# Pairs of channels side by side in the product banks, new spacing of side work, MLP pieces behind the transposes

## The chip, the cores and the metric

One core of a Trainium2 chip runs the whole program. The metric is the device time of one execution in microseconds. The kernel before took 25044.88 us (median of three, 25042.19 to 25059.74).

## The reference, cut to what matters

The input is 8 images of 56 x 56 pixels with 256 channels. Layer 0 is a transformer block with window attention: each image is cut into 7 x 7 windows of 64 pixels, every window picks the four windows that are nearest by the product of their mean query and key, and attends to these in 8 heads; a 5 x 5 depthwise convolution of the values (lepe) is added, then an output projection, then an MLP with Gelu. Layer 1 is a Mamba block over the pixels in raster order:

```
x = gelu(dwconv3x3(layernorm(src) @ w_in + b_in) + conv_b)      # 512 channels
dt_raw, B, C = split(x @ w_x)                                    # 16, 64, 64
dt = softplus(dt_raw @ w_dt + dt_bias);  A = -exp(A_log)
h = exp(dt*A) * h + (dt*x) * B;  y = sum_n(h * C) + x * D        # step by step over 3136 pixels
out = src + layernorm(y) @ w_out + b_out
```

The state h has 512 channels x 64 entries per image.

## The kernel before, in words

Five phases follow each other: qkv, routing, attention (phase_attention), the scan (phase_scan) and the output. The change touches the third and the fourth.

**Attention.** A strip is one row of seven windows of one image; there are 56. For window i of strip g TensorE runs score(i), then transpose_probs(i - 1), then attend(i - 1). Between them stand pieces of the tail of strip g - 1: project_out, transpose_xn, mlp_up, mlp_down, project_in (L876 to L912). VectorE takes the row maximum, lepe taps, the division by the row sum (divide) and the output; ScalarE takes the exponentials of window i (L942), then copies the transposed probabilities of window i - 1 out of PSUM (take_probs, L951), in that order, then Gelus. SP loads k_sel and v_sel of each window, each after register reads of the window's index.

**Scan.** A token row is one image row of all 8 images, 56 pixels each; there are 56 rows. A row has NDG = 16 units of GD = 32 channels, a unit has NJ = 8 tiles, a tile is 14 pixels (TS) of four images: 128 partitions hold 64 state entries of two images (a pair), and HP = 2 pairs lie in a tile. Per tile j of unit u, with K the tile's running number:

- `outer` (L1608): four bf16 matmuls make the products (dt*x)*B, two per pair, each 7 pixels x 32 channels. Pair i has a PSUM bank of its own, wB_ps[:, j % 2, i]; in it a channel has 15 slots (SL = TS + 1): slot 0 for the state with which it starts, then 14 pixels. A matmul writes pixel by pixel, so that neighbouring columns of its output lie 15 elements apart. Before pair i of tile K it waits until 2K + i - 3 single scans are done.
- `seed` (L1737, ScalarE) writes the last state of the tile two before (from hs, or from carry for the first two tiles) to the slots 0.
- `scan` (L1550, VectorE): two tensor_tensor_scan of 480 elements, one per pair, decay dA times state plus product, from PSUM into hs, a ring of four tiles.
- `spread` (TensorE) lays dt of the next unit over all partitions, two fills per tile in two buffers; `decay` (ScalarE) makes four exponentials of it into dA. At a unit's first tile decay waits until the last unit's scans are done, as they read that buffer.
- `contract` (TensorE, every other tile) multiplies hs by C; ScalarE copies the result (take_fan), GpSimd masks and folds it, SP stores y. GpSimd also keeps the last state of a unit (keep_carry) for the next row.

TensorE's order in a tile is outer, spread, contract, row_steps; ScalarE's is seed, decay, take_fan, row_steps.

**Side work.** The row two ahead is prepared piece by piece beside the tiles. A piece has a place in a table of steps: s is the tile's number in the row (0 to 127). The constants of L1181 say where each stage stands: CONV the steps per channel group of the convolution, of which there are four, each with three taps on TensorE; then the evacuations and the Gelu of 1792 elements; LOW and BC the matmuls for dt_raw, B and C; TURN the transposes of B; then from QUART on four quarters of QLEN steps, one per 128 channels. A quarter is a matmul (dtp), then on ScalarE abs, relu, exp, ln (the softplus), the casts dts0, dts1 into bf16 parts, and xs0, xs1; on GpSimd the sums and rests between; on TensorE the transposes xt; on VectorE one subtraction (x_rest, L1580). The offset o in a quarter says which tile has it. Exponential, Gelu and logarithm each need another table set on ScalarE, and the load of one has a row of its own. A piece waits for the semaphores of the pieces ahead of it, and whatever is queued behind it on its engine waits too. Rows 0 to 53 have such side work beside them; the last two have none.

SP issues per unit: load_x (seven transfers into x_diag for the next unit, held until TensorE is done with the last unit), load_steps, and in certain units load_bc, halo loads, store_x, store_xg, store_c, store_b (18 transfers), store_steps (six), and last store_y.

Of the kernel before, what the change touches and what calls it, by code (L numbers as in the profile page):

```python
# [9 lines left out]
ALU = mybir.AluOpType  # L10
# [385 lines left out]
def phase_attention(nc, x, QT, KT, VT, VN, IDX, lepe_w, lepe_b, wo_w, wo_b, ln2_g, ln2_b, w1, b1, w2, b2,  # L396
                    l1_g, l1_b, w_in, b_in, X2, XI):
    with ExitStack() as ctx:
# [385 lines left out]
        def _(pe):  # L784
# [91 lines left out]
            def strip(g, u, tail, tail_end):  # L876
                for i in range(NWIN):
# [3 lines left out]
                    if i > 0 and tail:  # L881
                        if i == 1:
                            project_out(g - 1)
                        if i == 2:
                            transpose_xn(g - 1, 1)
                        if i == 3:
                            mlp_up(g - 1, 2, 4)
                        if i == 4:
                            mlp_up(g - 1, 6, 8)
                        if i == 5:  # L890
                            mlp_down(g - 1, 1)
                        if i == 6:
                            mlp_down(g - 1, 3)
                    if i > 0:
                        transpose_probs(g, u, i - 1)
                    elif tail:
                        transpose_probs(g - 1, 1 - u, NWIN - 1)
                    if i == 2 and tail:
                        mlp_up(g - 1, 0, 1)
                    if i == 3 and tail:  # L900
                        mlp_up(g - 1, 4, 5)
                    if i == 0 and tail_end:
# [132 lines left out]
def phase_scan(nc, a, XI, CD, XG, DTR, XR, BR, CTR, Y):  # L1035
    with ExitStack() as ctx:
# [14 lines left out]
        RING = 4  # L1051

# [7 lines left out]
        dA = [sb(f"dA{v}", [P, NST, PAIRS_B, GD, SL]) for v in range(2)]  # L1060
# [5 lines left out]
        hs = sb("hs", [P, RING, HP, GD, SL])  # L1066
# [30 lines left out]
        wB_ps = ps("wB_ps", [P, 2, HP, 512])  # L1097
# [80 lines left out]
        def by_dve(n, step):  # L1178
            return len(BY_DVE) * n + BY_DVE.index(step) + 1

        CONV, LOW, BC, TURN, QUART, QLEN = 16, 60, 65, 72, 76, 12  # L1181
# [3 lines left out]
                                                                                NST * PAIRS_B * TAU])  # L1185

# [22 lines left out]
        def _(sp):  # L1209
# [89 lines left out]

            def row_of_tokens(y, v, more, ahead, further):  # L1300
                after, newer, newest = y + 1, y + 2, y + 3
                for u in range(NDG):
# [3 lines left out]
                    if u == 1 and more:  # L1306
                        load_bc(after, 1 - v)
                    if u + 1 < NDG or more:
# [3 lines left out]
                        wait(sp, seeded, NJ * unit)  # L1312
# [6 lines left out]
                    if ahead and u in (1, 3, 5):  # L1319
                        load_halo(newer, (u + 1) // 2)  # L1320
# [871 lines left out]
```

## Time and profile before

| | |
|---|---|
| median of three runs | 25044.88 us |
| the profiled execution | 25044.08 us, its span 25042.3 us |
| TensorE busy, share of the span | 20929.7 us, 84% |
| VectorE | 19911.2 us, 80% |
| ScalarE | 17085.7 us, 68% |
| GpSimd | 9754.7 us, 39% |
| mean granted clock of TensorE | 0.933 |

The shares mix phases. In 40 slices of the span VectorE stands at 4 to 6 tenths in the first ten and at 8 to 9 in the scan; ScalarE at 3 to 4, then 8. The first scan starts at 6520.3 us, the last at 23552.7 us. How to read the rows below: PE is TensorE's matmuls, PEld its weight loads, DVE VectorE, ACT ScalarE, POOL GpSimd, SPq SyncE's queue; a group of instructions gives busy time, mean duration, and the idle time of the engine just before them with what ended it. In a time line, equal instructions in a row are one line with their count, and a start less the start before is the pace; the duration of one matmul has its way through the array in it.

### The profile page before, as it was taken

Reading aid. Unit: us, or ns where it says so; the run is one execution under the profiler, and the core shown is the slowest. Engines: PE = TensorE matmul, PEld = TensorE weight load, DVE = VectorE, ACT = ScalarE, POOL = GpSimd, SP = SyncE. Lnnn points to the kernel's source line nnn. Section 1 sums busy time; section 2 is a strip of 40 time slices with the busy share of each in tenths; the row PEclk is TensorE's granted clock in tenths of the full one; section 3 lists DMA queues with packets and bytes.
Section 4 is the critical chain, followed back from the end, with each engine's and each line's share of the span. In section 5 each row is a group of like instructions: output and inputs, shape, how many; then the busy total and the mean of one; then the engine's idle time right before and its main releaser. Section 6 shows DMA issues by size and latency. Waiting matters only on the chain. (4 is left out here: it accounts for less than half of the span.)

```text
span 25042.3 us, 562231 instructions
## 1 busy us (share of the span) xinstructions
PE 20929.7 (84%) x141828; PEld 10594.3 (42%) x141828; DVE 19911.2 (80%) x24115; ACT 17085.7 (68%) x48102; POOL 9754.7 (39%) x22607
## 2 busy tenths in 40 slices
PE   8777777776688888888888888888888888888877
PEld 5455555554233333333333333333333333333444
DVE  4566666665599998999998989899999999999733
ACT  3343443443688888888888888888888888888521
POOL 0000000001455555555555555555555555555311
PEclk9888888888899999999999999999999999999988
DMA  4322222222222222222222222222222222222233
GB/s 149 108 74 72 73 73 72 73 73 63 54 51 51 51 51 51 51 52 50 51 51 50 51 50 51 50 52 51 52 52 51 52 51 52 51 51 45 56 106 100
DMA packets 4264333, 1545.17 MB, mean 62 GB/s; under 512 B 3422705, under 2 KB 4064882, under 8 KB 4260995
## 3 DMA queue, kind: packets, MB, share of 16 engines
q1 hardware_dynamic: 4260995, 1507.12, 27.3%
q8 instruction: 1307, 21.41, 0.4%
q14 instruction: 2031, 16.64, 0.2%
HBM read 996.62 MB, written 509.55 MB: 60 GB/s over the span
## 5 line engine op out<-in xcount | busy, mean ns | idle before, releaser
L1560 DVE TENSOR_TENSOR_SCAN s_hs<-s_dA,s_wB_ps 128x480 f32<-128x480 f32 x14336 | 15341.6, 1134 | 1589.9 <-ACT s_wB_ps L1747 1389.4
L1757 ACT ACTIVATE s_dA<-s_dt_ps,s_A_sb 128x224 f32<-128x224 f32 x28672 | 10583.1, 473 | 643.0 <-DVE s_hs L1560 616.6
L1621 PE MATMUL s_wB_ps<-s_x_diag,s_b_rows 126*128 126x224 bf16 x28672 | 7142.6, 396 | 471.5 <-DVE s_hs L1560 411.4
L1634 PE MATMUL s_dt_ps<-s_dt_rows,s_pick 72*128 72x448 bf16 x14336 | 4761.5, 382 | 1605.0 <-ACT s_dA L1757 1540.0
L1409 POOL TENSOR_TENSOR s_own<-s_fan,s_mask 128x224 f32<-128x224 f32 x3584 | 2244.8, 626 | 6668.9 <-ACT s_fan L1769 6658.0
L1621 PEld LDWEIGHTS s_wB_ps<-s_x_diag,s_b_rows 126*128 126x128 bf16 x28672 | 2751.4, 115 | 4527.7 <-DVE s_hs L1560 2673.4
L1647 PE MATMUL s_fan_ps<-s_hs,s_c_cols 128*32 128x224 f32 x57344 | 3792.3, 381 | 2.7 <-DVE s_hs L1560 2.7
L1634 PEld LDWEIGHTS s_dt_ps<-s_dt_rows,s_pick 72*128 72x128 bf16 x14336 | 1786.3, 125 | 3995.8 <-ACT s_dA L1757 3483.4
L1747 ACT ACTIVATE s_wB_ps<-s_hs 128x64 f32<-128x64 f32 x5376 | 1625.3, 302 | 1530.9 <-PE s_wB_ps L1621 1519.3
L1647 PEld LDWEIGHTS s_fan_ps<-s_hs,s_c_cols 128*32 128x32 f32 x57344 | 1736.9, 111 | 1352.7 <-issue 816.7
L942 ACT ACTIVATE b_probs<-b_scores,b_neg_max 128x256 f32<-128x256 f32 x1568 | 720.7, 472 | 2045.9 <-DVE b_neg_max L699 2045.9
L687 DVE SCALAR_TENSOR_TENSOR b_lepe<-b_v_halo,b_lepe_k,b_lepe 128x432 f32<-128x432 f32 (+2 forms) x2688 | 1607.6, 669 | 0.0
L1413 POOL TENSOR_TENSOR s_three<-s_own 128x96 f32<-128x96 f32 x3584 | 1310.2, 366 | 281.1
L1769 ACT ACTIVATE s_fan<-s_fan_ps 128x224 f32<-128x224 f32 x3584 | 1364.6, 381 | 4.0 <-PE s_fan_ps L1647 4.0
L661 POOL TENSOR_TENSOR b_rstd<-b_var_eps,b_half 112x4 f32<-112x4 f32 x56 | 57.0, 1017 | 3203.0 <-DVE b_var_eps L98 3203.0
L696 DVE TENSOR_REDUCE b_row_max<-b_scores 128x4 f32<-128x1024 f32 x392 | 479.0, 1222 | 1009.4 <-PE b_scores L796 1008.2
L796 PE MATMUL b_scores<-b_k_sel,b_q_blk 128*128 128x256 f32 x3136 | 928.2, 446 | 327.6 <-DMA b_k_sel<-KT 220.6
L1421 POOL TENSOR_TENSOR s_two<-s_three,s_own 128x32 f32<-128x32 f32 x3584 | 1042.7, 291 | 0.0
L1425 POOL TENSOR_TENSOR s_y_sb<-s_two 128x32 f32<-128x32 f32 x3584 | 896.6, 250 | 315.3 <-POOL s_two L1421 67.2
L860 PE MATMUL b_tail_ps<-b_w_sb,b_hid 128*112 128x256 f32 x3584 | 868.3, 398 | 98.4 <-ACT b_hid L969 98.4
L1420 POOL TENSOR_TENSOR s_two<-s_three 128x32 f32<-128x32 f32 x3584 | 859.8, 240 | 151.3
L796 PEld LDWEIGHTS b_scores<-b_k_sel,b_q_blk 128*128 128x128 f32 x3136 | 666.6, 221 | 528.7 <-issue 417.6
(194 smaller groups left out, 20965.5 us busy)
## 6 DMA issues: line engine op xcount, KB each, us to landing
s_x_diag<-XR SPq DMA_DIRECT2D x6272, 36.0 KB
s_x_halo<-XI SPq DMA_DIRECT2D x672, 224.0 KB, 3.9
b_k_sel<-KT SPq DMA_DIRECT2D x1568, 64.0 KB, 1.9
b_v_sel<-VN SPq DMA_DIRECT2D x1568, 64.0 KB, 2.2
DTR<-s_dts SPq DMA_DIRECT2D x1344, 56.0 KB
XR<-s_xs SPq DMA_DIRECT2D x2352, 32.0 KB, 1.9
s_dt_rows<-DTR SPq DMA_DIRECT2D x896, 84.0 KB
Y<-s_y_sb SPq DMA_DIRECT2D x896, 64.0 KB, 2.2
```

Source lines behind the costliest of these rows:

```text
L687: step = nc.vector.scalar_tensor_tensor(grid, src, tap, grid, ALU.mult, ALU.add)
L796: last = nc.tensor.matmul(scores[:, j // 2, (j % 2) * NKEY:(j % 2 + 1) * NKEY], q_blk[u][:, i, j // 2, 2 * (j % 2):2 * (j % 2) + 2, :], k_ ...
L1409: nc.gpsimd.tensor_tensor(own[:, :, :], fan[st % 2][:, :, :], mask[:, :].rearrange("p (d t) -> p d t", d=1).broadcast_to([P, GD, TAU]), AL ...
L1413: nc.gpsimd.tensor_tensor(three[:, :, :], own[:, :, 0:3], own[:, :, 3:6], ALU.add).then_inc(folded, 1)
L1421: nc.gpsimd.tensor_tensor(two[:, 1, :], three[:, :, 2], own[:, :, 6], ALU.add).then_inc(folded, 1)
L1560: nc.vector.tensor_tensor_scan(hs[:, j % RING, i, :, :].rearrange("p d t -> p (d t)"), dA[u % 2][:, st, HP * half + i, :, :].rearrange("p ...
L1621: last = nc.tensor.matmul(by_time[:, 1 + TAU * g:1 + TAU * g + TAU, :], b_rows[v][:, (NG * st + g) * PAIRS_B + p, :], x_diag[u % 2][:, :, ...
L1634: nc.tensor.matmul(dt_ps[:, f % 2, 0:T].rearrange("p (d n) -> p d n", d=2), pick[:, 2 * f // QD, :], dt_rows[v][:, d:d + 2, :], start=True ...
L1647: last = nc.tensor.matmul(fan_ps[32 * p:32 * p + 32, 0:GD * TAU], c_cols[v][:, NST * p + st, g, :, :].rearrange("k h t -> k (h t)"), hs[:, ...
L1747: nc.scalar.activation(start, state, ACT.Copy).then_inc(seeded, 1)
L1757: step = nc.scalar.activation(dA[u % 2][:, :, :, d, 1:SL].rearrange("n s p t -> n p s t"), dt_ps[:, f % 2, i * T // 2:(i + 1) * T // 2].re ...
L1769: nc.scalar.activation(fan[st % 2][:, :, :].rearrange("p d t -> p (d t)"), fan_ps[:, 0:GD * TAU], ACT.Copy).then_inc(fan_taken, 1)
```

## The change

1. Attention: in windows 1, 4, 5 and 6 the piece on TensorE (project_out, mlp_up(6, 8), mlp_down(1), mlp_down(3)) goes from ahead of transpose_probs to between it and attend. Windows 2 and 3 are as they were.
2. Scan, layout: the two banks of a tile are one stretch of 960 elements around the border between them. Within a pair's 480, the channels 2m and 2m + 1 lie side by side at each pixel: element (m, t, q) with q the channel's parity. dA and hs get a dimension for the parity. The two scans of a tile are now one per parity over both pairs, reading PSUM with a step of two. `outer` waits once per tile for both scans of the tile two before; scanned and wB_ready count tiles, not halves. Seed, decay, keep_carry, contract follow the layout.
3. Scan, timetable: the constants and offsets below, the three taps of a group in three successive tiles instead of every fourth, abs and relu in two tiles, xs2 at o = 15 of its own quarter.
4. SP: halo loads, load_bc and stores in other units; x in five parts; two waits are for wB_ready instead of seeded. place_c on GpSimd goes from unit 8 to 10.

The diff, changed lines only (dA's memset, and the views of hs used at the start for A_log and pick, follow the new shapes and are left out):

```diff
@@ -878,27 +878,26 @@
-    if i > 0 and tail:
-        if i == 1:
-            project_out(g - 1)
-        if i == 2:
-            transpose_xn(g - 1, 1)
-        if i == 3:
-            mlp_up(g - 1, 2, 4)
-        if i == 4:
-            mlp_up(g - 1, 6, 8)
-        if i == 5:
-            mlp_down(g - 1, 1)
-        if i == 6:
-            mlp_down(g - 1, 3)
+    if i == 2 and tail:
+        transpose_xn(g - 1, 1)
+    if i == 3 and tail:
+        mlp_up(g - 1, 2, 4)
+    if i == 1 and tail:
+        project_out(g - 1)
+    if i == 4 and tail:
+        mlp_up(g - 1, 6, 8)
+    if i == 5 and tail:
+        mlp_down(g - 1, 1)
+    if i == 6 and tail:
+        mlp_down(g - 1, 3)
@@ -1057,13 +1057,13 @@
-    dA = [sb(f"dA{v}", [P, NST, PAIRS_B, GD, SL]) for v in range(2)]
+    dA = [sb(f"dA{v}", [P, NST, 2, PAIRS_B, GD // 2, SL]) for v in range(2)]
-    hs = sb("hs", [P, RING, HP, GD, SL])
+    hs = sb("hs", [P, RING, 2, HP, GD // 2, SL])
@@ -1178,11 +1178,20 @@
-    CONV, LOW, BC, TURN, QUART, QLEN = 16, 60, 65, 72, 76, 12
+    CONV, LOW, BC, TURN, QUART, QLEN = 9, 37, 43, 50, 55, 17
+    def products(j):
+        whole = wB_ps[:, j % 2, :, :].rearrange("p b n -> p (b n)")
+        return whole[:, BANK - GD * SL:BANK + GD * SL]
+    def product_slots(j, b):
+        return products(j)[:, b * GD * SL:(b + 1) * GD * SL].rearrange("p (m t q) -> p t m q", t=SL, q=2)
@@ -1270,7 +1279,7 @@
-    wait(sp, seeded, TILES * (y - 1) + 1 if not isinstance(y, int) or y > 0 else 0)
+    wait(sp, wB_ready, TILES * (y - 1) + 1 if not isinstance(y, int) or y > 0 else 0)
@@ -1297,37 +1306,39 @@
+    PARTS = (0, 2, 5, 8, 11, 14)
-            if u == 1 and more:
+            if u == 7 and more:
-                wait(sp, seeded, NJ * unit)
+                wait(sp, wB_ready, NJ * unit)
-            if ahead and u in (1, 3, 5):
-                load_halo(newer, (u + 1) // 2)
-            if more and 2 <= u < 9:
-                store_x(after, 2 * (u - 2), 2 * (u - 1))
+            if ahead and u < DT - 1:
+                load_halo(newer, u + 1)
+            if more and 2 <= u < 7:
+                store_x(after, PARTS[u - 2], PARTS[u - 1])
+            if ahead and u == 5:
+                store_xg(newer)
+            if ahead and u == 6:
+                store_c(newer)
-                store_xg(newer)
-            if ahead and u == 9:
-                store_c(newer)
-            if ahead and u == 10:
-            if ahead and u in (11, 12, 14):
-                store_steps(newer, (11, 12, 14).index(u))
+            if ahead and u in (9, 11, 13):
+                store_steps(newer, (9, 11, 13).index(u))
@@ -1396,9 +1407,10 @@
-    pool.wait_ge(scanned, 2 * NJ * (NDG * y + u) + 2 * j + 2)
-    nc.gpsimd.tensor_tensor(carry[:, u, half, :, :], hs[:, j % RING, :, :, TS],
-                            ones[:, 0:HP * GD].rearrange("p (b d) -> p b d", b=HP), ALU.mult
+    pool.wait_ge(scanned, NJ * (NDG * y + u) + j + 1)
+    nc.gpsimd.tensor_tensor(carry[:, u, half, :, :].rearrange("p b (m q) -> p q b m", q=2),
+                            hs[:, j % RING, :, :, :, TS],
+                            ones[:, 0:HP * GD].rearrange("p (q b m) -> p q b m", q=2, b=HP), ALU.mult
@@ -1448,14 +1460,14 @@
-    if s == QUART:
+    if s == QUART + 1:
-    if t < DT and o == 3:
+    if t < DT and o == 4:
@@ -1465,12 +1477,12 @@
-    if t < DT and o == 4:
+    if t < DT and o == 6:
-    if t < DT and o == 5:
+    if t < DT and o == 7:
@@ -1482,16 +1494,16 @@
-    if t < DT and o == 7:
+    if t < DT and o == 9:
-    if t < DT and o == 9:
+    if t < DT and o == 11:
-    if t > 0 and o == 0:
-        pool.wait_ge(row_act, by_act(n, f"xs1{t - 1}"))
-        part = xs[2][:, :, (t - 1) * P:t * P]
-        nc.gpsimd.tensor_tensor(part, x_rest[:, :, :], xs[1][:, :, (t - 1) * P:t * P], ALU.subtract
+    if t < DT and o == 15:
+        pool.wait_ge(row_act, by_act(n, f"xs1{t}"))
+        part = xs[2][:, :, t * P:(t + 1) * P]
+        nc.gpsimd.tensor_tensor(part, x_rest[:, :, :], xs[1][:, :, t * P:(t + 1) * P], ALU.subtract
@@ -1501,7 +1513,7 @@
-    if u == NDG // 2 and j < 2 * NG and more:
+    if u == 10 and j < 2 * NG and more:
@@ -1552,15 +1564,16 @@
-    dve.wait_ge(wB_ready, 2 * K + 2)
+    dve.wait_ge(wB_ready, K + 1)
-    for i in range(HP):
-        nc.vector.tensor_tensor_scan(
-            hs[:, j % RING, i, :, :].rearrange("p d t -> p (d t)"),
-            dA[u % 2][:, st, HP * half + i, :, :].rearrange("p d t -> p (d t)"),
-            wB_ps[:, j % 2, i, 0:GD * SL], 0.0, ALU.mult, ALU.add).then_inc(scanned, 1)
+    for q in range(2):
+        last = nc.vector.tensor_tensor_scan(
+            hs[:, j % RING, q, :, :, :].rearrange("p b m t -> p (b m t)"),
+            dA[u % 2][:, st, q, HP * half:HP * half + HP, :, :].rearrange("p b m t -> p (b m t)"),
+            products(j).rearrange("p (n q) -> p q n", q=2)[:, q, :], 0.0, ALU.mult, ALU.add)
+    last.then_inc(scanned, 1)
@@ -1571,7 +1584,7 @@
-    if 0 <= t < DT and o == 10:
+    if 0 <= t < DT and o == 13:
@@ -1613,16 +1626,15 @@
+    wait(pe, scanned, K - 1)
-        wait(pe, scanned, 2 * K + i - 3)
-        by_time = wB_ps[:, j % 2, i, 0:GD * SL].rearrange("p (d t) -> p t d", t=SL)
-            last = nc.tensor.matmul(by_time[:, 1 + TAU * g:1 + TAU * g + TAU, :],
-                                    b_rows[v][:, (NG * st + g) * PAIRS_B + p, :],
-                                    x_diag[u % 2][:, :, NG * st + g, p, :],
-                                    start=g == 0, stop=g == NG - 1, skip_group_check=True)
-        last.then_inc(wB_ready, 1)
+            last = nc.tensor.matmul(product_slots(j, i)[:, 1 + TAU * g:1 + TAU * g + TAU, :, :],
+                             b_rows[v][:, (NG * st + g) * PAIRS_B + p, :],
+                             x_diag[u % 2][:, :, NG * st + g, p, :].rearrange("k t (m q) -> k t m q", q=2),
+                             start=g == 0, stop=g == NG - 1, skip_group_check=True)
+    last.then_inc(wB_ready, 1)
@@ -1638,7 +1650,7 @@
-    pe.wait_ge(scanned, 4 * q + 4)
+    pe.wait_ge(scanned, 2 * q + 2)
@@ -1647,28 +1659,29 @@
-                hs[:, (2 * st + p // HP) % RING, p % HP, :, 1 + TAU * g:1 + TAU * g + TAU],
+                hs[:, (2 * st + p // HP) % RING, :, p % HP, :, 1 + TAU * g:1 + TAU * g + TAU
+                   ].rearrange("k q m t -> k m q t"),
-    if t < DT and step % 4 == 0 and step < 4 * CK:
+    if t < DT and step < CK:
-        kx = ORDER[step // 4]
+        kx = ORDER[step]
-                start=step == 0, stop=step == 4 * (CK - 1), skip_group_check=True)
-        if step == 4 * (CK - 1):
+                start=step == 0, stop=step == CK - 1, skip_group_check=True)
+        if step == CK - 1:
@@ -1696,7 +1709,7 @@
-    if 0 <= t < DT and o == 7:
+    if 0 <= t < DT and o == 9:
@@ -1737,13 +1750,13 @@
-    act.wait_ge(wB_ready, 2 * K + 2)
+    act.wait_ge(wB_ready, K + 1)
-        state = carry[:, u, j, :, :]
+        state = carry[:, u, j, :, :].rearrange("p b (m q) -> p b m q", q=2)
-        state = hs[:, (j - 2) % RING, :, :, TS]
-    start = wB_ps[:, j % 2, :, 0:GD * SL].rearrange("p b (d t) -> p b d t", t=SL)[:, :, :, 0]
+        state = hs[:, (j - 2) % RING, :, :, :, TS].rearrange("p q b m -> p b m q")
+    start = products(j).rearrange("p (b m t q) -> p b m t q", b=HP, t=SL, q=2)[:, :, :, 0, :]
@@ -1751,11 +1764,11 @@
-    wait(act, scanned, 2 * NJ * (unit - 1))
+    wait(act, scanned, NJ * (unit - 1))
-        dA[u % 2][:, :, :, d, 1:SL].rearrange("n s p t -> n p s t"),
+        dA[u % 2][:, :, d % 2, :, d // 2, 1:SL].rearrange("n s p t -> n p s t"),
@@ -1772,14 +1785,14 @@
-    if t < DT and s % CONV == TAPS:
+    if t < DT and s % CONV == CK + 1:
-    if s == (DT - 1) * CONV + TAPS + 1:
+    if s == (DT - 1) * CONV + CK + 3:
@@ -1799,7 +1812,7 @@
-    if s == TURN + 3:
+    if s == QUART - 1:
@@ -1813,29 +1826,30 @@
+    if o == 2:
-    if o == 2:
+    if o == 3:
-    if o == 3:
+    if o == 5:
-    if o == 6:
+    if o == 8:
-    if o == 8:
+    if o == 10:
-    if o == 9:
+    if o == 11:
-    if o == 11:
+    if o == 14:
```

## Rows read from the trace of the kernel before

**Rows 1.** Busy us (count) by stretch, granted clock: loaded part, slow slice, no side work

```profile
12146.00:12323.00 177.00, 148.63 (x1004) 66.95 (x996) 151.15 (x144) 151.23 (x428) 104.91 (x232) 0.92 0.20 42
...
12230.00:12240.00 10.00, 7.02 (x34) 2.75 (x33) 5.85 (x7) 7.75 (x19) 8.71 (x15) 0.69 0.17 25
...
23000.00:23500.00 500.00, 443.81 (x3313) 201.68 (x3311) 498.56 (x476) 411.28 (x1307) 226.07 (x657) 1.00 0.14 30
```

**Rows 2.** Groups by form: busy us, mean ns of one, idle before and its releasers

```profile
L1560 DVE TENSOR_TENSOR_SCAN s_hs<-s_dA,s_wB_ps 128x480 f32<-128x480 f32 x14336 | 15341.6, 1134 | 1589.9 <-ACT s_wB_ps L1747 1389.4 <-PE s_wB_ps L1621 76.7 <-PE s_fan_ps L1647 32.2
...
L1747 ACT ACTIVATE s_wB_ps<-s_hs 128x64 f32<-128x64 f32 x5376 | 1625.3, 302 | 1530.9 <-PE s_wB_ps L1621 1519.3
...
L1747 ACT ACTIVATE s_wB_ps<-s_carry 128x64 f32<-128x64 f32 x1792 | 426.7, 238 | 549.2 <-PE s_wB_ps L1621 483.9 <-POOL s_carry L1400 57.3
...
L1580 DVE TENSOR_TENSOR s_x_rest<-s_row_ps,s_xs 128x512 f32<-128x512 f32 x224 | 149.4, 667 | 115.5 <-ACT s_xs L1836 115.5
```

**Rows 3.** Time line of VectorE over one row: start, us, count, idle before

```profile
12009.16 136.87 DVE L1560 TENSOR_TENSOR_SCAN s_hs<-s_dA,s_wB_ps 128x480 f32<-128x480 f32 x128
...
12232.64 2.20 DVE L1560 TENSOR_TENSOR_SCAN s_hs<-s_dA,s_wB_ps 128x480 f32<-128x480 f32 x2 [1.24 <-ACT s_wB_ps L1747]
12235.81 2.20 DVE L1560 TENSOR_TENSOR_SCAN s_hs<-s_dA,s_wB_ps 128x480 f32<-128x480 f32 x2 [0.97 <-ACT s_wB_ps L1747]
12239.95 6.51 DVE L1560 TENSOR_TENSOR_SCAN s_hs<-s_dA,s_wB_ps 128x480 f32<-128x480 f32 x6 [1.94 <-ACT s_wB_ps L1747]
...
12312.67 8.46 DVE L1560 TENSOR_TENSOR_SCAN s_hs<-s_dA,s_wB_ps 128x480 f32<-128x480 f32 x8
```

**Rows 4.** Time line of TensorE in a quiet stretch

```profile
12061.91 0.94 PE L1667 MATMUL s_row_ps<-s_x_halo,s_conv_diag 128*32 128x440 f32 x8
...
12064.02 1.01 PE L1647 MATMUL s_fan_ps<-s_hs,s_c_cols 128*32 128x224 f32 x16
12064.96 0.93 PE L1621 MATMUL s_wB_ps<-s_x_diag,s_b_rows 126*128 126x224 bf16 x4
12065.69 0.58 PE L1634 MATMUL s_dt_ps<-s_dt_rows,s_pick 72*128 72x448 bf16 x2
12066.11 0.54 PE L1621 MATMUL s_wB_ps<-s_x_diag,s_b_rows 126*128 126x224 bf16 x2
```

**Rows 5.** Time line of ScalarE: a quiet seed, the Gelu, around a logarithm

```profile
12065.93 0.28 ACT L1747 ACTIVATE s_wB_ps<-s_hs 128x64 f32<-128x64 f32 x1 [0.51 <-PE s_wB_ps L1621]
...
12146.47 1.70 ACT L1785 ACTIVATE s_xg<-s_xg 128x1792 f32<-128x1792 f32 x1
...
12231.68 0.58 ACT L1823 ACTIVATE s_lg<-s_ex 128x448 f32<-128x448 f32 x1
12232.16 0.26 ACT L1747 ACTIVATE s_wB_ps<-s_hs 128x64 f32<-128x64 f32 x1
12232.44 1.28 ACT L1757 ACT_TABLE_LOAD   x1
```

**Rows 6.** Time line of TensorE behind that logarithm

```profile
12234.58 1.23 PE L1634 MATMUL s_dt_ps<-s_dt_rows,s_pick 72*128 72x448 bf16 x2 [2.56 <-ACT s_dA L1757]
...
12237.39 1.68 PE L1621 MATMUL s_wB_ps<-s_x_diag,s_b_rows 126*128 126x224 bf16 x4
```

**Rows 7.** Time line of the SP queue: DMA issues of units 10 and 11

```profile
12204.53 0.45 SPq L1247 DMA_DIRECT2D BR<-s_bs  x1
...
12218.88 6.42 SPq L1292 DMA_DIRECT2D s_x_diag<-XR  x7
...
12226.24 4.49 SPq L1256 DMA_DIRECT2D DTR<-s_dts  x6
```

**Rows 8.** Who waited for whom, ScalarE: us in total, times, longest

```profile
ACT b_probsT L951 <- PE b_pt L808: 156.8, 221, 1.0
```

**Rows 9.** Time line of ScalarE in a strip: windows 4 and 5

```profile
3090.73 1.02 ACT L951 ACTIVATE b_probsT<-b_pt 128x1024 f32<-128x1024 f32 x1 [0.48 <-PE b_pt L808]
...
3104.07 1.02 ACT L951 ACTIVATE b_probsT<-b_pt 128x1024 f32<-128x1024 f32 x1 [0.93 <-PE b_pt L808]
```

More of the change, by code:

```diff
@@ L1051, in phase_scan @@
         RING = 4
+        BANK = 512
         ident = sb("ident", [P, P])
@@ L1095, in phase_scan @@
         xs = [sb(f"xs{j}", [P, NTT, DN], BF16) for j in range(NSP)]
-        wB_ps = ps("wB_ps", [P, 2, HP, 512])
+        wB_ps = ps("wB_ps", [P, 2, HP, BANK])
         dt_ps = ps("dt_ps", [P, 2, 512])
@@ L1144, in phase_scan @@
         w_x = a["L1_conv_w_x"].rearrange("(t p) n -> p t n", p=P)
-        A_log = hs[:, 0, :, :, :].rearrange("p b d s -> p (b d s)")[:, 0:DT * P].rearrange(
+        A_log = hs[:, 0, :, :, :, :].rearrange("p q b m s -> p (q b m s)")[:, 0:DT * P].rearrange(
             "p (t h n) -> p t h n", t=DT, h=2)
-        pick_f = hs[:DROW, 1, :, :, :].rearrange("p b d s -> p (b d s)")[:, 0:NQ * P].rearrange(
+        pick_f = hs[:DROW, 1, :, :, :, :].rearrange("p q b m s -> p (q b m s)")[:, 0:NQ * P].rearrange(
             "p (q h n) -> p q h n", q=NQ, h=2)
@@ L1371, in _ @@
                 nc.gpsimd.memset(c_cols[v][:, :, :, :, :], 0.0).then_inc(s_ready, 1)
-                nc.gpsimd.memset(dA[v][:, :, :, :, :], 0.0).then_inc(s_ready, 1)
+                nc.gpsimd.memset(dA[v][:, :, :, :, :, :], 0.0).then_inc(s_ready, 1)
             nc.gpsimd.memset(dtx[:, :], 0.0).then_inc(s_ready, 1)
```

## The prediction, made before the kernel after was run

> **What bounds the kernel now.** I read the windows first, then the grouped instructions, then single stretches of the time line. The scan phase is about 17,000 of the 25,042 us. A token row without side work keeps VectorE 99.7% busy (498.56 of 500 us); the loaded part of an ordinary row keeps it at 151.15 of 177, with ScalarE as busy (151.23) and TensorE's granted clock down to 0.92, in one 10 us slice 0.69 [rows 1]. So the scans on VectorE are the floor, and what can be won is its idle time: the group of scans has 1589.9 us of it, 1389.4 put down to the seeds on ScalarE [rows 2].
>
> Where it lies in a row: 128 scans run back to back in 136.87 us, 1.069 us each, so a tile (two scans) takes 2.14 us. That stretch holds the twelve convolution taps, so those are free. Between the two moments of a row that follow the last remainder step lie 303.5 us (12312.67 less 12009.16). The work is 256 x 1.069, four subtractions of 0.667 less an overlap of some 0.1, and one of half the length, 276.3; the idle time is 27.2 us a row [rows 2, 3]. It falls in the four quarters that make the time steps and, the rest, behind the Gelu. In a quarter the gaps 1.24, 0.97 and 1.94 follow each other, 4.15 together [rows 3]; times four that is 16.6, and some 10 are left for the Gelu's part and small ones.
>
> **Parts of the change, in the scan phase.**
>
> *Pairs in the product banks.* Today a product matmul writes 224 columns with a step of 15 elements. Four take 0.73 us from their start to that of the next instruction (12064.96 to 12065.69), 0.18 each. The two time-step matmuls right after write 448 neighbouring columns each and take 0.42 for both, 0.21 each [rows 4]. Per column that is 0.81 against 0.47 ns, so the step costs something, and a pair of neighbours ought to lower it. I bound a product matmul from both sides: 0.18 (nothing gained) and 0.09 (224 columns at 2.4 GHz, the clock of 1.00 that quiet stretches show [rows 1]). I take 0.10 to 0.11, as its weights must also be loaded, so 0.42 per tile in place of 0.73.
> The Trainium skill speaks two ways here. "PSUM — Partial Sum Buffer", Specifications, has it that any access pattern that isn't contiguous slows matmuls; by that the price stays 0.18, which is rival B. "Advanced Engine Details and Errata", PSUM Cachelines, wants every two consecutive elements contiguous; by that it is the lower end. No row of this trace has a matmul that writes in pairs.
>
> *One wait for both scans.* TensorE now starts a tile's products when both scans of two tiles ago are done; today its first half may start one scan earlier. From that moment: 0.42 plus 0.2 until the last matmul is through, 0.28 of seed [rows 5], 0.9 in all, where one tile (2.14) is allowed. Today the whole batch is 0.93 long, and the seed starts 0.97 after it (12065.93) [rows 4, 5]. So in quiet tiles the wait is covered by the scan of the tile between, with 1.2 to spare. If that cover is gone (a late ScalarE) the loss is 0.3 at most per gap. Fewer semaphore increments: nothing.
>
> *Scans by parity.* Same number, same 480 elements, but the PSUM operand is read with a step of two and over two banks. No row shows it. Below nothing: no reason for a gain. Above: the seed that reads a stride in SBUF takes 302 ns, the one that reads neighbours 238, 64 ns for 64 elements, 1.0 ns each [rows 2]. A scan spends 1069/480 = 2.2 ns per element, a plain subtraction that also reads PSUM 667/512 = 1.3 with its fixed part. One extra fetch fits in what the scan waits anyway; I take 0, and keep 1.0 ns per element as rival D. Seeds: same 64 elements, same stride on the input: 0. The carry copy on GpSimd, with a step of two on its output: GpSimd is under half busy (226 of 500) [rows 1], 0.
>
> *Timetable.* The work is the same; what moves is its spacing. Base load of ScalarE: 411.28/500 of a tile, 1.76 us, so 0.38 free per tile [rows 1]. A quarter brings some 7.4 us to it: eight operations, each taken at the logarithm's 0.58 or a little more, and two table loads of 1.28 [rows 5]. Twelve tiles free 4.6, seventeen free 6.5. What cannot be spread is the logarithm: load 1.28, 0.58, seed, load 1.28 [rows 5]. Worked out for the new order, from the end of a scan two tiles back: seed done at 0.95; rest of the tile 1.48; load 1.28; logarithm 0.58; next seed 0.28: 4.57, due at 4.28, gap 0.3 (today 1.24, since the exponential stands in the tile before, abs and relu together in the one before that). Then load plus tile, 1.28 + 1.76 = 3.04 against 2.14: gap 0.9 (today 0.97). Third gap, today 1.94: TensorE had been idle 2.56, and then its four products took 1.68 in place of 0.93 [rows 6], in the slice with clock 0.69. If the clock falls again, pairs at 1.2 GHz cost what strided writes cost now at 2.4, so 0.75 less: 1.2 left; if it holds, none; I take 0.6. The quarter's other gaps: 0.3, for steps that fall in the first tile of a unit, where ScalarE's decays wait for the last unit's scan. Sum 2.1, four times 8.4.
> Gelu: 0.95 + 1.48 + 1.28 + 1.70 [rows 5] + 0.28 = 5.69, gap 1.4, then 0.9 and 0.6. The low-rank matmuls now come four tiles after it, not two, and the two evacuations of B in one tile leave 0.9. Together 3.8.
> The taps now stand in three tiles running. TensorE per tile: products 0.42, time steps 0.42, half a contraction 0.5, tap 0.94 [rows 4], 2.3 against 2.14: 0.5 late over three tiles, inside the 1.2 to spare. 0, and about 2 us a row if the products stay at 0.18.
> Idle after: 8.4 + 3.8 = 12.2 a row, 15.0 less than today, in the 54 rows with side work: 810 us.
>
> *Transfers on SP.* Halo loads go to units 0 to 2, stores of x in five larger parts, the load of B and C from unit 1 to 7. The tight place is unit 8: the load of x_diag (6.4), 18 stores of B (12204.53 to about 12216.7, 12.2) and y come to some 20 us in a unit of 17.1 (8 x 2.14), as they do today in unit 10 [rows 7]. The queue then starts unit 9 three us late: x_diag 6.4, stores of the steps 4.5 [rows 7] and their landing, which ends about 1.5 tiles ahead of the cast of the next quarter that waits for it. Covered by 3 us; each us beyond would cost 54. The load of B and C (15 transfers, at the 0.64 us that a store of B takes at most 10 us) goes ahead of unit 8's x_diag: 16 of 17.1. I take 0 for the queue; bound 100 us, one late unit of 2 us a row.
>
> **Attention phase.** In windows 1, 4, 5 and 6 of a strip the MLP or output piece moves from before the transposes to behind them. ScalarE copies the transposed probabilities in order after its exponentials, and waits for the transposes: 156.8 us in all [rows 8]. That is the most that the move can give; the rest of TensorE's own wait is for the exponentials and the copy itself. One strip shows 0.48 in window 4, 0.93 in 5 and in 6 [rows 9], since then the copy follows the exponentials at once and the piece, longer than the copy's 1.02, covers it. Window 1 waits for its exponentials, which come late from VectorE: 0. The next score is behind TensorE alone there, so 2.3 a strip arrives: 55 x 2.34 = 129 us. Bounds: 157, and 50 if the loads of k, whose queue isn't moved, become the wait.
>
> **Sum**: 810 + 129 = 939. The profiled execution took 25044.1 (span 25042.3 and 1.8 around it), as the median, 25044.9. So 24,105.
>
> **Rivals.**
> - A: ScalarE's bursts keep their gaps and relief on TensorE turns into waiting. For it: 1389.4 of the 1589.9 stand against ScalarE, which is 85% busy in the loaded part. Against it: the third gap ended with TensorE. Idle 22 a row: 5.2 x 54 + 100 = 380 less, 24,665.
> - B: pairs don't speed the products. Third gaps stay (1.3 x 5), taps 2, the later start 0.3 at 12 gaps: 12.2 + 12 = 24 a row; 3.2 x 54 + 129 = 300 less, 24,740.
> - C: spacing hides all but the table loads' second gaps: 5 a row, 22.2 x 54 + 129: 1330 less, 23,715.
> - D, slower: the scan pays the stride of two in PSUM. It decides from 939/14336 = 65 ns per scan, 0.14 ns per element; at the full 1.0 ns, 480 ns x 14336 = 6881 more, 30,985. Against it: the 2.2 ns per element that it spends.
> - The change could also do nothing that counts: a new wait of 15 us a row, say a late store. Only with several mishaps.
>
> **How the numbers follow.** Forecast 0.56; A 0.12; B 0.10; C 0.12; D 0.07; nothing 0.03. 0.2% is 50 us, about what a measurement of this kernel can tell from no change. Faster: 0.56 + 0.12 + 0.10 + 0.12 = 0.90, less 0.01 for a partly paid stride; same 0.03; slower 0.08. The forecast's own range: 9 to 16 us idle a row and 80 to 157 from attention, 23,900 to 24,360. To leave out no more than two in ten it goes up to A and half way to C: 23,780 to 24,680.
>
> **What would show it.** Scans still at 1129 ns; product matmuls four in about 0.42 to 0.45 us; the copy in attention without a wait for the transposes; scans' idle time near 700 us; after each logarithm two gaps and a small third; a row of 288 to 289 us. It is wrong if scans are longer, if four products still take 0.7, or if the idle time after logarithm and Gelu stands at 20 us a row or more.

## The result, and the profile after

The kernel after takes 24,813.2 us (median of 4 runs, 24,778.7 to 24,848.2) against 25,052.3 (median of 4 in the same comparison, 25,042.2 to 25,103.1). The ratio is 0.990, 95% interval 0.988 to 0.991. So it is faster, by 239 us or 1.0%, where 939 were predicted; 24,105 and the range up to 24,680 are both missed. The profiled execution took 24,805.2 (span 24,803.4).

The groups of the kernel after, from the grouped instructions (columns as in [rows 2]; the scan, the product matmuls, the time-step matmuls, the contraction, the seed that reads SBUF with a stride):

```profile
L1572 DVE TENSOR_TENSOR_SCAN s_hs<-s_dA,s_wB_ps 128x480 f32<-128x480 f32 x14336 | 15256.4, 1132 | 1533.1 <-ACT s_wB_ps L1760 1494.1 <-issue 1.8 <-ACT s_dA L1770 1.5
...
L1646 PE MATMUL s_dt_ps<-s_dt_rows,s_pick 72*128 72x448 bf16 x14336 | 4991.9, 396 | 1643.5 <-ACT s_dA L1770 1543.6 <-DMA s_dt_rows<-DTR 6.8
L1633 PE MATMUL s_wB_ps<-s_x_diag,s_b_rows 126*128 126x224 bf16 x28672 | 4472.8, 284 | 1734.3 <-DVE s_hs L1572 1686.4 <-issue 24.9
L1659 PE MATMUL s_fan_ps<-s_hs,s_c_cols 128*32 128x224 f32 x57344 | 4253.0, 419 | 2.0 <-DVE s_hs L1572 1.6
...
L1760 ACT ACTIVATE s_wB_ps<-s_hs 128x64 f32<-128x64 f32 x5376 | 1667.0, 310 | 1357.9 <-PE s_wB_ps L1633 1318.5
```

The scans last what they lasted [rows 2], and their idle time is 1533.1 against 1589.9. The forecast wanted about 700. What should have got quicker on TensorE did: the mean of a product matmul is 284 ns, 396 before. But TensorE now waits 1686.4 us for the scans in front of them, and its other work has grown longer, the contraction to a mean of 419 ns from 381. The same two groups of the kernel before:

```profile
L1621 PE MATMUL s_wB_ps<-s_x_diag,s_b_rows 126*128 126x224 bf16 x28672 | 7142.6, 396 | 471.5 <-DVE s_hs L1560 411.4 <-issue 36.6
...
L1647 PE MATMUL s_fan_ps<-s_hs,s_c_cols 128*32 128x224 f32 x57344 | 3792.3, 381 | 2.7 <-DVE s_hs L1560 2.7
```

The stretches say why the other work is longer (windows of the same 16,600 us of the scan phase, first the kernel before, then after; columns as in [rows 1]):

```profile
6600.00:23200.00 16600.00, 14575.83 (x104980) 6476.53 (x104972) 15029.88 (x14196) 13952.22 (x41155) 8769.66 (x21584) 0.96 0.26 51
```

```profile
6600.00:23200.00 16600.00, 13285.09 (x106010) 6186.18 (x106013) 15107.60 (x14351) 14068.11 (x41556) 8874.25 (x21774) 0.88 0.26 51
```

TensorE is busy 1290 us less and is granted 0.88 of its clock, no longer 0.96. As the lower level is half the upper, that is 8% of the stretch at 1.2 GHz before and 24% after.

The time line of VectorE over one row of the kernel after (start, us, count, idle before), which answers to [rows 3]:

```profile
12144.89 50.70 DVE L1572 TENSOR_TENSOR_SCAN s_hs<-s_dA,s_wB_ps 128x480 f32<-128x480 f32 x48 [1.88 <-ACT s_wB_ps L1760]
12198.38 2.20 DVE L1572 TENSOR_TENSOR_SCAN s_hs<-s_dA,s_wB_ps 128x480 f32<-128x480 f32 x2 [2.80 <-ACT s_wB_ps L1760]
...
12288.79 2.20 DVE L1572 TENSOR_TENSOR_SCAN s_hs<-s_dA,s_wB_ps 128x480 f32<-128x480 f32 x2 [0.58 <-ACT s_wB_ps L1760]
12292.13 2.20 DVE L1572 TENSOR_TENSOR_SCAN s_hs<-s_dA,s_wB_ps 128x480 f32<-128x480 f32 x2 [1.14 <-ACT s_wB_ps L1760]
...
12302.55 2.20 DVE L1572 TENSOR_TENSOR_SCAN s_hs<-s_dA,s_wB_ps 128x480 f32<-128x480 f32 x2 [1.14 <-ACT s_wB_ps L1760]
12305.66 2.20 DVE L1572 TENSOR_TENSOR_SCAN s_hs<-s_dA,s_wB_ps 128x480 f32<-128x480 f32 x2 [0.91 <-ACT s_wB_ps L1760]
12308.82 4.45 DVE L1572 TENSOR_TENSOR_SCAN s_hs<-s_dA,s_wB_ps 128x480 f32<-128x480 f32 x4 [0.96 <-ACT s_wB_ps L1760]
...
12383.45 2.20 DVE L1572 TENSOR_TENSOR_SCAN s_hs<-s_dA,s_wB_ps 128x480 f32<-128x480 f32 x2 [0.70 <-ACT s_wB_ps L1760]
12386.49 2.20 DVE L1572 TENSOR_TENSOR_SCAN s_hs<-s_dA,s_wB_ps 128x480 f32<-128x480 f32 x2 [0.85 <-ACT s_wB_ps L1760]
12389.67 10.78 DVE L1572 TENSOR_TENSOR_SCAN s_hs<-s_dA,s_wB_ps 128x480 f32<-128x480 f32 x10 [0.97 <-ACT s_wB_ps L1760]
```

The first line's gap (1.88) stands among the convolution taps, where the forecast had none. The second is the Gelu's. The gaps at 12288.79 and 12292.13 follow the first steps of the second quarter; in the row that [rows 3] shows, the kernel before has one gap of 0.50 at that place (12227.00). The two groups of three gaps are those behind the second and the fourth logarithm.

**Lost time by stage.** The page's idle time hides part of the loss: an instruction is profiled for 1.13 us, but in an undisturbed stretch the next one starts 1.0443 us after it, in every kernel here, so a delay below 0.09 us leaves no idle time. I therefore worked out, for each tile, how much later it starts than 2.0886 us (two scans) after the tile ahead of it, less 0.58 or 0.32 where a subtraction stands between, and took means over rows 1 to 53. A row without any loss takes 270.0 us. In brackets is the part that falls in tiles whose products run while the granted clock is 1.2 GHz (taken 1.3 us ahead of the tile's first scan):

```
us lost a row        before      pairs alone  timetable alone  after
row start            2.3 (1.3)   1.4 (0.5)    2.7 (0.7)        2.4 (1.4)
taps, quiet tiles    2.4 (0.0)   0.5 (0.0)    5.6 (0.1)        3.1 (1.8)
Gelu                 6.9 (2.2)   5.8 (1.3)    5.2 (1.8)        4.6 (1.9)
low rank, B, turn    3.2 (0.0)   1.3 (0.1)    4.0 (0.0)        2.0 (0.5)
four quarters       20.7 (7.7)  22.5 (14.3)  19.9 (6.2)       20.8 (11.6)
sum                 35.5 (11.2) 31.6 (16.2)  37.4 (8.8)       32.8 (17.1)
row, us              305.5       301.5        307.4            302.7
```

(Parts are rounded.) The two columns in the middle are experiments, below. Between before and after the loss at full clock fell from 24.3 to 15.7 a row; the loss at 1.2 GHz rose from 11.2 to 17.1.

### The profile page after: what moved, and what is told of

Its sections match the earlier page's. It is cut to its first block and busy times, and to the rows that moved or that the text cites. A ratio compares the mean times of both kernels' runs of the same rounds, so it can differ in the third digit from the quotient of the medians.

```text
span 24803.4 us, 551389 instructions
## 1 busy us (share of the span) xinstructions
PE 19500.9 (79%) x141828; PEld 10215.1 (41%) x141828; DVE 19820.2 (80%) x24115; ACT 17069.9 (69%) x48102; POOL 9807.8 (40%) x22607
## 3 DMA queue, kind: packets, MB, share of 16 engines
q1 hardware_dynamic: 4260995, 1507.12, 27.5%
## 5 line engine op out<-in xcount | busy, mean ns | idle before, releaser
L1572 DVE TENSOR_TENSOR_SCAN s_hs<-s_dA,s_wB_ps 128x480 f32<-128x480 f32 x14336 | 15256.4, 1132 | 1533.1 <-ACT s_wB_ps L1760 1494.1
L1646 PE MATMUL s_dt_ps<-s_dt_rows,s_pick 72*128 72x448 bf16 x14336 | 4991.9, 396 | 1643.5 <-ACT s_dA L1770 1543.6
L1633 PE MATMUL s_wB_ps<-s_x_diag,s_b_rows 126*128 126x224 bf16 x28672 | 4472.8, 284 | 1734.3 <-DVE s_hs L1572 1686.4
L1633 PEld LDWEIGHTS s_wB_ps<-s_x_diag,s_b_rows 126*128 126x128 bf16 x28672 | 2500.3, 105 | 5167.4 <-DVE s_hs L1572 3471.0
L1659 PE MATMUL s_fan_ps<-s_hs,s_c_cols 128*32 128x224 f32 x57344 | 4253.0, 419 | 2.0 <-DVE s_hs L1572 1.6
L1646 PEld LDWEIGHTS s_dt_ps<-s_dt_rows,s_pick 72*128 72x128 bf16 x14336 | 1486.2, 104 | 3393.5 <-ACT s_dA L1770 3176.3
L1659 PEld LDWEIGHTS s_fan_ps<-s_hs,s_c_cols 128*32 128x32 f32 x57344 | 1815.1, 119 | 1551.1 <-issue 1119.9
```

What stands on the lines that cost most here:

```text
L1572: last = nc.vector.tensor_tensor_scan(hs[:, j % RING, q, :, :, :].rearrange("p b m t -> p (b m t)"), dA[u % 2][:, st, q, HP * half:HP * ha ...
L1633: last = nc.tensor.matmul(product_slots(j, i)[:, 1 + TAU * g:1 + TAU * g + TAU, :, :], b_rows[v][:, (NG * st + g) * PAIRS_B + p, :], x_dia ...
L1646: nc.tensor.matmul(dt_ps[:, f % 2, 0:T].rearrange("p (d n) -> p d n", d=2), pick[:, 2 * f // QD, :], dt_rows[v][:, d:d + 2, :], start=True ...
L1659: last = nc.tensor.matmul(fan_ps[32 * p:32 * p + 32, 0:GD * TAU], c_cols[v][:, NST * p + st, g, :, :].rearrange("k h t -> k (h t)"), hs[:, ...
```

## The experiments

Four kernels were run, in one comparison, with the kernel before at 25,056.3 us (median of 9 runs). Each was timed in 5 rounds.

**The attention order alone.** Only the first three hunks of the diff (the pieces of project_out, transpose_xn, mlp_up and mlp_down behind the transposes).

> Only the new order of pieces in the attention strips, the rest as before. By the prediction's sum 129 us less. The traces put the start of the scans at 6378.5 after and 6520.3 before, 142 us apart, so if the whole of that is the strips: 24,905 to 24,920. Rival, if the shift came from elsewhere (the first rows made ahead of the scans): no more than 50 us less.

Measured: 24,917.5, ratio 0.9949 (0.9936 to 0.9963), so 139 us less, with 93 to 160 in the interval. ScalarE's wait for the transposes, which [rows 8] has at 156.8 us, is left in one window of a strip (waits of this kernel, us in total, times, longest):

```profile
ACT b_probsT L950 <- PE b_pt L808: 27.7, 56, 1.0
```

The kernel after has 27.5. Windows 4, 5 and 6 lost the wait, 129 us, and that is the term of the sum. What is left is window 3, whose piece the change leaves ahead of the transposes.

**The pairs alone.** The layout with its single wait and increment (and SP's two waits for wB_ready), on the old timetable. An excerpt of the edit:

```diff
-                    by_time = wB_ps[:, j % 2, i, 0:GD * SL].rearrange("p (d t) -> p t d", t=SL)
...
+                        last = nc.tensor.matmul(product_slots(j, i)[:, 1 + TAU * g:1 + TAU * g + TAU, :, :],
...
-                    last.then_inc(wB_ready, 1)
+                last.then_inc(wB_ready, 1)
```

> Only the pairs and their single wait, on the old timetable. Theory (TensorE, relieved, gets its clock cut, and the slower time steps, contractions and taps put the products late): granted clock of the scan phase under 0.92, idle time in front of scans in quiet stretches too, 24,900 to 25,150. Rival A (the pairs help, ScalarE's bursts keep the gaps): clock as before at 0.96, third gaps gone, 24,800 or less. Rival (the single wait for both scans costs): quiet tiles show gaps with the clock at 1.00.

Measured: 24,846.0, ratio 0.9919 (0.9903 to 0.9934), 210 us less. It lies between the theory's range and the rival's. The clock did fall, to 0.90 in the same stretch. But the theory had gaps in quiet stretches too, and there are none (time line of VectorE, the first tile of a row and the undisturbed stretch behind it):

```profile
12230.69 2.20 DVE L1571 TENSOR_TENSOR_SCAN s_hs<-s_dA,s_wB_ps 128x480 f32<-128x480 f32 x2 [1.76 <-ACT s_wB_ps L1759]
12233.73 107.07 DVE L1571 TENSOR_TENSOR_SCAN s_hs<-s_dA,s_wB_ps 128x480 f32<-128x480 f32 x102 [0.83 <-ACT s_wB_ps L1759]
```

102 scans in 107.07 us are 1.050 us each, where [rows 3] has 128 in 136.87, 1.069. So "the new wait costs" fell as a theory: with it the quiet stretch is quicker than before. The scan did not get quicker either. From the first scan of a tile to the second the usual step is 1.045 in both kernels; the kernel before loses 0.11 and 0.23 us ahead of the second and third tile of the units in the stretch of the taps, which its idle time mostly doesn't show. With the pairs they are 0.02 and 0.04. This is worth 1.9 us a row in the stretch of the taps. What the pairs gain in the rest (0.9, 1.1, 1.9) is partly given back in the quarters, 1.8.

**The timetable alone.** All constants, offsets and SP's order of the kernel after, with the strided products and the two waits of before. An excerpt of the edit:

```diff
-        CONV, LOW, BC, TURN, QUART, QLEN = 16, 60, 65, 72, 76, 12
+        CONV, LOW, BC, TURN, QUART, QLEN = 9, 37, 43, 50, 55, 17
```

> Only the new timetable, with the products as before in strides. Theory: TensorE stays as busy as before, so the clock of the scan phase stays at 0.95 or more, the quiet stretches have no gaps, and the spacing shows its worth: idle in front of scans 900 to 1300 us, 24,500 to 24,850. Rival A (the bursts of ScalarE keep their gaps under any spacing): idle within 100 us of before's 1590, 25,000. Taps in successive tiles with long products: up to 2 us a row, 110 us, as the prediction had it.

Measured: 25,193.7, ratio 1.0062 (1.0049 to 1.0076), 137 us more than before. Neither theory had that; only the last sentence of the expectation priced the taps, at up to 2 us a row. The clock of the scan stayed at 0.96, and the row's loss at 1.2 GHz fell from 11.2 to 8.8, so this loss is not the clock's. The table says where it arises: the quarters win only 0.8 us a row and the Gelu 1.7, and the taps lose 3.2, the row's start 0.4, the low-rank part 0.8. That is 1.9 a row or some 100 us; in the profiled runs the last stage, which the edit leaves alone, is 46 us longer as well. The time line of TensorE at one group of taps:

```profile
12046.90 1.02 PE L1649 MATMUL s_fan_ps<-s_hs,s_c_cols 128*32 128x224 f32 x16
12047.70 0.97 PE L1669 MATMUL s_row_ps<-s_x_halo,s_conv_diag 128*32 128x448 f32 x8
12048.60 0.93 PE L1623 MATMUL s_wB_ps<-s_x_diag,s_b_rows 126*128 126x224 bf16 x4
12049.32 0.58 PE L1636 MATMUL s_dt_ps<-s_dt_rows,s_pick 72*128 72x448 bf16 x2
12049.83 0.95 PE L1669 MATMUL s_row_ps<-s_x_halo,s_conv_diag 128*32 128x440 f32 x8
12050.71 0.93 PE L1623 MATMUL s_wB_ps<-s_x_diag,s_b_rows 126*128 126x224 bf16 x4
12051.44 0.58 PE L1636 MATMUL s_dt_ps<-s_dt_rows,s_pick 72*128 72x448 bf16 x2
12051.95 1.01 PE L1649 MATMUL s_fan_ps<-s_hs,s_c_cols 128*32 128x224 f32 x16
12052.78 0.92 PE L1669 MATMUL s_row_ps<-s_x_halo,s_conv_diag 128*32 128x440 f32 x8
12053.63 0.93 PE L1623 MATMUL s_wB_ps<-s_x_diag,s_b_rows 126*128 126x224 bf16 x4
```

There is no idle time in it: TensorE is the bound. A group of three taps that starts in a tile with a contraction meets two contractions, any other one; a tile with both, a tap and a contraction, is too long. The last tile takes 2.92 us from its products to the next ones (12050.71 to 12053.63) where 2.09 are allowed. VectorE's gaps there are 0.87 and 0.67:

```profile
12050.14 4.29 DVE L1562 TENSOR_TENSOR_SCAN s_hs<-s_dA,s_wB_ps 128x480 f32<-128x480 f32 x4 [0.87 <-ACT s_wB_ps L1749]
12055.10 17.20 DVE L1562 TENSOR_TENSOR_SCAN s_hs<-s_dA,s_wB_ps 128x480 f32<-128x480 f32 x16 [0.67 <-ACT s_wB_ps L1749]
```

Before, a tap stood in every fourth tile, always one without a contraction, and cost nothing.

**More work on TensorE, against the slow clock.** The kernel after; in tiles of even number without a piece of side work on TensorE each time-step matmul runs three times. Nothing is left out of the computation. An excerpt of the edit:

```diff
-                            spread(NDG * y + u + 1, (u + 1) % 2, FPJ * j, FPJ * j + FPJ)
+                            spread(NDG * y + u + 1, (u + 1) % 2, FPJ * j, FPJ * j + FPJ,
+                                   0 if pieces(NJ * u + j) else 0 if j % 2 else 2)
```

> The changed kernel, but in tiles of even number without a piece of side work each of the two time-step matmuls is run three times (the same result, written again): 0.84 us more of TensorE in tiles where it had waited 1.15. Theory: the clock of the scan phase comes back to 0.95 or more, the time steps and contractions fall to their quick durations, the quiet stretches lose their gaps, idle 700 to 1100, 24,100 to 24,450. Rival A: clock up, gaps as they are, 24,800. If the work added only delays the products: over 24,850.

Measured: 24,896.3, ratio 0.9942 (0.9928 to 0.9955) to before; 83 us above the kernel after, if the two comparisons may be laid side by side. The clock rose in the same stretch only to 0.93, and the tiles at 1.2 GHz fell from 26 to 14 a row. But the added matmuls hold up ScalarE's decays, which had waited for them 6.6 us in all in the kernel after (the groups of decays and of both kinds of time-step matmul in this kernel):

```profile
L1779 ACT ACTIVATE s_dA<-s_dt_ps,s_A_sb 128x224 f32<-128x224 f32 x28672 | 10637.3, 475 | 1138.7 <-PE s_dt_ps L1654 639.6 <-DVE s_hs L1572 450.8
```

```profile
L1654 PE MATMUL s_dt_ps<-s_dt_rows,s_pick 72*128 72x448 bf16 x14336 | 5062.4, 373 | 1305.1 <-ACT s_dA L1779 1255.9 <-DMA s_dt_rows<-DTR 6.7
...
L1652 PE MATMUL s_dt_ps<-s_dt_rows,s_pick 72*128 72x448 bf16 x10960 | 3180.3, 374 | 277.7 <-ACT s_dA L1779 277.7
```

So my filler was no clean test: it put 639.6 us of waiting on the very engine whose lateness makes the gaps. It shows that this much work, put there, costs more than the clock that it wins. It doesn't show what a better clock alone would be worth.

**The sum of the parts.** 139 + 210 − 137 = 212 us less, against 239 for the whole. With intervals of some 35 us each, the parts add. By the same addition attention order and pairs on the old timetable would take about 24,705, some 100 less than the kernel after; this was not run. Nor was a timetable with the taps kept to tiles without a contraction. Also not run: the strided layout with a single wait, and a filler that ScalarE doesn't wait for.

## Why the prediction was wrong, by its own steps

**Product matmuls, 0.73 to 0.42: right.** Four start in 0.39 to 0.40 us where the clock is at 2.4 GHz. Time line of TensorE in the kernel after:

```profile
12374.45 0.56 PE L1633 MATMUL s_wB_ps<-s_x_diag,s_b_rows 126*128 126x224 bf16 x4 [0.90 <-DVE s_hs L1572]
12374.84 0.69 PE L1646 MATMUL s_dt_ps<-s_dt_rows,s_pick 72*128 72x448 bf16 x2
```

From 12374.45 to 12374.84. Rival B fell. The Trainium skill's "Advanced Engine Details and Errata", PSUM Cachelines, asks for two consecutive elements, and the trace agrees: 0.10 us each for 224 columns, at the lower end. The rule on any access pattern that isn't contiguous, in the Trainium skill's "PSUM — Partial Sum Buffer", Specifications, which the section PSUM Cachelines states too, is not borne out: the pairs aren't contiguous with each other, and their 224 columns take 0.10 us, no more than half of the 0.21 that 448 neighbouring columns take [rows 4].

**Scans by parity, 0; the single wait, 0: no loss, as foreseen.** Rival D fell: 1132 against 1134 ns. The single wait was measured only together with the pairs. What the term missed is on the other side: quiet tiles were not at their floor before. I took 1.069 us for the pace of the scans; it is 1.044, so a row had lost 35.5 us and not 27.2.

**The taps, 0: wrong.** The step took "half a contraction 0.5" in every tile and the lateness as "inside the 1.2 to spare". A contraction is whole and stands in every second tile, so a group of taps meets two of them or one. The timetable alone shows what this costs the strided products with little of the slow clock in it: 8.3 us a row in taps and row start (0.8 at 1.2 GHz) against 4.7 before (1.3). In the kernel after they cost 5.5, against the 1.9 that the pairs alone leave: 3.6 a row, about 190 us over 54 rows. 1.1 of the 5.5 stand in tile 0 and 3.9 in tiles 1, 2, 10, 12, 26 and 28, at the taps. But only about 1 of the 3.6 falls in tiles at full clock; the rest falls in tiles at 1.2 GHz (3.2 of the 5.5, against 0.5 with the pairs alone). The forecast had priced the taps at 2.4 GHz only.

**The quarter, 2.1 of idle time: wrong, and the largest term.** The four were to fall by 8.2 us a row; by lost time they stand at 20.7 and 20.8. The idle time can be laid beside the forecast's own terms, as means over rows 1 to 53. The first line is the four tiles from the first gap behind a logarithm (ln) on:

```
idle, us a quarter    forecast  before  pairs alone  timetable alone  after
four tiles behind ln  1.8       3.7     3.1          3.0              2.6
all other gaps        0.3       0.6     1.8          1.1              1.7
```

So the step that failed most is "the quarter's other gaps: 0.3": they measured 1.7, 5.8 us a row too much for the four. The gaps behind the logarithm did fall, but to 2.6 and not to 1.8, which is 3.3 a row for the four. Of the 8.9 us that a row of the kernel after loses in the other tiles of its quarters, 7.1 fall at 1.2 GHz; before it was none of 4.1. (Behind the logarithms the part at 1.2 GHz went the other way, from 7.7 to 4.5.)

The gaps behind the logarithm: the sum there began with "seed done at 0.95", that is with a ScalarE that has caught up. It hasn't. Time line of ScalarE ahead of the logarithm of the last quarter, with the clock at 2.4 GHz:

```profile
12372.91 0.65 ACT L1827 ACTIVATE s_ex<-s_row_ps,s_dt_bias 128x448 f32<-128x448 f32 x1
12373.43 0.31 ACT L1760 ACTIVATE s_wB_ps<-s_hs 128x64 f32<-128x64 f32 x1
...
12375.70 0.37 ACT L1760 ACTIVATE s_wB_ps<-s_hs 128x64 f32<-128x64 f32 x1
...
12379.47 0.45 ACT L1760 ACTIVATE s_wB_ps<-s_hs 128x64 f32<-128x64 f32 x1
12379.67 1.65 ACT L1770 ACTIVATE s_dA<-s_dt_ps,s_A_sb 128x224 f32<-128x224 f32 x4
12381.33 1.28 ACT L1837 ACT_TABLE_LOAD   x1
12382.63 0.58 ACT L1837 ACTIVATE s_lg<-s_ex 128x448 f32<-128x448 f32 x1
12383.11 0.21 ACT L1760 ACTIVATE s_wB_ps<-s_carry 128x64 f32<-128x64 f32 x1
```

ScalarE has no idle time from the first to the last of them. From seed to seed it takes 2.27 us with the relu in between and 2.00 with the exponential, where a tile of scans takes 2.09, so it wins back nothing of its lateness until 1.77 in the one tile that is left ahead of the load. The seed at 12379.47 is done 1.1 us after the scan two tiles back (the run of 18 scans from 12363.85 puts that end near 12378.55), not 0.95; from there to the load lie 1.66, where I had 1.48; and two tiles are 4.18, not 4.28. The first gap is 0.70 here, not 0.3 (1.0 in the mean of all quarters); the second is 0.85, for 0.9; the third 0.97, for 0.6, in the branch in which "the clock falls again": its products take 0.72 from start to start (12388.29 to 12389.01), after TensorE had waited 2.11 for the decays.

```profile
12385.47 0.36 PE L1646 MATMUL s_dt_ps<-s_dt_rows,s_pick 72*128 72x448 bf16 x1 [2.11 <-ACT s_dA L1770]
12386.15 0.55 PE L1646 MATMUL s_dt_ps<-s_dt_rows,s_pick 72*128 72x448 bf16 x1 [0.32 <-ACT s_dA L1770]
12386.64 1.72 PE L1659 MATMUL s_fan_ps<-s_hs,s_c_cols 128*32 128x224 f32 x16
12388.29 0.93 PE L1633 MATMUL s_wB_ps<-s_x_diag,s_b_rows 126*128 126x224 bf16 x4
12389.01 0.73 PE L1646 MATMUL s_dt_ps<-s_dt_rows,s_pick 72*128 72x448 bf16 x2
```

The other gaps, whose cause is nowhere in the forecast: TensorE at 1.2 GHz is slower than VectorE also ahead of the logarithm. At the second quarter of the same row:

```profile
12282.01 0.56 PE L1633 MATMUL s_wB_ps<-s_x_diag,s_b_rows 126*128 126x224 bf16 x4 [1.75 <-DVE s_hs L1572]
...
12285.70 1.86 PE L1710 MATMUL s_row_ps<-s_dt_low,s_wdt_sb 16*128 16x448 f32 x2
12287.49 0.93 PE L1633 MATMUL s_wB_ps<-s_x_diag,s_b_rows 126*128 126x224 bf16 x4
12288.21 0.95 PE L1646 MATMUL s_dt_ps<-s_dt_rows,s_pick 72*128 72x448 bf16 x2
12289.09 1.72 PE L1659 MATMUL s_fan_ps<-s_hs,s_c_cols 128*32 128x224 f32 x16
12290.75 0.93 PE L1633 MATMUL s_wB_ps<-s_x_diag,s_b_rows 126*128 126x224 bf16 x4
```

TensorE had waited 1.75; soon after everything takes nearly double, and it works without a pause, 3.26 us from the products of one tile to those of the next (12287.49 to 12290.75). The gaps 0.58 and 1.14 on VectorE are these. I had put the clock into one gap of the sum, the third, and asked what pairs cost at 1.2 GHz; I did not ask what contraction, time steps and dtp cost there, nor whether less work brings more of it. The table of lost time has the quarters' loss at full clock at 13.0 before and 9.2 after, and at 1.2 GHz at 7.7 and 11.6: the gain is there, and is given back. With the pairs alone it is 8.2 and 14.3, with the timetable alone 13.7 and 6.2. So the gain at full clock came with the pairs; the wider spacing, from which the forecast had most of its 15 us a row, took nothing off the quarters' loss at full clock. The row lengths of the kernel after go with the clock too: over rows 1 to 52 they correlate at 0.93 with the number of tiles at 1.2 GHz; the 13 rows with fewest (19.2) take 298.3 us, those with most (33.2) 308.2. Before there is no such relation (306.0 and 305.2). What is shown is that TensorE is the bound in such stretches, and where. That the slow clock causes all of this difference is argued only: gaps also make TensorE idle, and idle stretches stand ahead of the drops (1.75 and 2.11 us in the lines above), so cause may run both ways, and the filler did not part them.

**The Gelu and the low-rank part, to 3.8: half right.** By idle time they fell from 8.9 to 5.8 (in the terms of the forecast from about 10). The first gap is 2.5 to 2.6 us in the mean of every kernel run, where I had 1.4. It was summed from the same start, a ScalarE that is on time; which term of it is short I have not taken apart.

**SP's queue, 0: right.** What the taps wait for their loads is 80.5 us in all, 80.0 before, and no other load of the scan stands among TensorE's larger waits.

**Attention, 129: right in mechanism and size**, 139 measured alone. The trace also explains why it doesn't show in full in the total: the profiled scans start 142 us earlier and end 282 earlier, but the last stage, which the change leaves alone, took 1488 us in the profile before at a granted clock of 0.88, and 1532 after, at 0.84. The four experiments have it at 1514 to 1541, and in the part of it from 23,650 to 24,860 us the clock at 0.84 to 0.86 (before 0.89). Why the clock differs there stays open.

**The whole.** Rival A, "relief on TensorE turns into waiting", had the sign of what happened and 24,665; its reason, ScalarE's bursts, fits the gaps behind logarithm and Gelu, not the others. It had no price for the taps, and the clock as a cost of the relief was in no rival.

## What to carry to other kernels

Where the granted clock of TensorE changes within a trace, a shorter matmul isn't a gain until the trace of after shows the rest of the engine at the old pace: price every instruction of a stretch at both clocks, not only the changed one. When pieces are put into the gaps of a periodic schedule, add up each tile as it stands, with what comes only every second tile; a mean over tiles hides the one that overflows. And take the floor from the shortest start-to-start time, as idle time between overlapping instructions hides small delays.

## What the runs showed of the hardware

- A matmul that writes pairs of neighbours in PSUM, the pairs 30 elements apart (bf16 in, 224 columns), starts every 0.10 us at 2.4 GHz, and 0.18 at 1.2 GHz; single elements 15 apart had taken 0.18 at 2.4 GHz, 0.37 where the clock was at 1.2.
- The scan reads PSUM at a stride of two, across two banks, at the same pace: 1.044 us from start to start in both layouts.
- Busy 9% less (13,285 for 14,576 us in 16,600), TensorE was granted 0.88 for 0.96 of its clock; the contraction's mean rose from 381 to 419 ns. The busy time alone doesn't order the clocks: with the pairs alone it was lower still, 13,177 us, at 0.90.
